# A graph-attention layer with residual and layer norm: table scores with stationary weights, another order on VectorE, and no filler matmuls in later rounds

## The chip, the core and the metric

The kernel runs on one core of a Trainium2 chip. The metric is the device time of one execution in microseconds (us), from the first to the last instruction with what lies around them. Lower is better.

## The reference

100,000 nodes with 128 features, 50,000 edges sorted by target node, 64 features per edge, 4 heads of 32.

```python
h = (x @ W_node).reshape(N, H, F)
e = (edge_attr @ W_edge).reshape(-1, H, F)
score = (h*a_src).sum(-1)[src] + (h*a_dst).sum(-1)[dst] + (e*a_e).sum(-1)
score = where(score >= 0, score, 0.2 * score)
alpha = softmax of score over the edges that share a dst     # per head
agg   = segment_sum(alpha[..., None] * h[src], dst)
out   = layernorm(x + agg / max(number of edges of the node, 1))
```

## The kernel before, in words

Everything is float32. Edges are cut into 391 tiles of 128, tiles into 13 groups of 32 (`GT`), and a group is worked through in 16 slots of two tiles (a pair). The engines run hand-written programs that are kept in step by semaphores. Nodes without an edge need only a layer norm, so `x` is first copied to a DRAM tensor `y` in ten pieces (L1001), the sums of the edges are added into `y`, and in the end `y` is normed in 25 chunks of 4096 rows.

**The table.** The score of a target node, `x @ w_dst`, 4 numbers per node, is kept for all nodes in SBUF (`q_all`, in the buffer `looked`). `x` comes in as 196 quads of 512 nodes (99 loads, L462). For a quad TensorE (PE) turns 4 blocks of 128x128 (`q_turn`, L649), ScalarE (ACT) copies the 512 columns to SBUF (`q_copy`, L968), and PE multiplies (`q_dot`, L660): each of the 4 blocks is loaded as the weights and `w_wide`, 96 columns of which 4 count, moves past it, so nodes lie on the partitions and 24 quads fill a bank. Then ACT stores the bank (`q_store`, L976). Four quads come first, and rounds 0 to 3 carry 12, 18, 26 and 136 quads in their slots.

**The rounds.** In round i three groups are under way: group i is gathered, turned (`turn`, L734 and L735), copied (L917) and projected (`project`, L762 and L769) to messages and scores; group i-1 goes through the softmax in 9 steps on VectorE (DVE), dealt to slots by `steps` (L1350), with 6 transposes on PE (`turns`); group i-2 is summed over edges of one target: `message` (L1335) multiplies by the weights, `expand` (L808, L811) transposes, ACT copies decays (L946, L947), `scan` (L1347) is a running sum on DVE, `back` (L819) transposes again, and `copy_z` (L955; for the first three groups `z_early`, L1357, on DVE) writes the sum. The first three groups (`KG`) fetch the score of the target by gathering its row. From group 3 on it is looked up in the table: `spread` (L691) on PE, `hot` (L1223) on DVE, `look_up` (L711) on PE against 8 table columns, and for 8 tiles at a time `pick` on DVE: a mask (L1229), a product (L1234) and a sum (L1246). The look-ups of group 3 have a stretch of their own after round 3, at whose start PE waits for the whole table (L855). It is followed by an addition for tiles whose nodes span more than 8 table columns (L878, L1390, L1021). Rounds 4 to 14 follow.

**Filler matmuls.** `busy(bank)` (L675) multiplies an identity by 384 columns into a bank that is overwritten next. It stands in `spread` for the look-ups of the stretch after round 3, and in `turn` from pair 64 (`MIXED`, group 4) on.

**GpSimd (POOL)** issues all indirect DMAs in order: gathers of source rows (L542) and of target rows (L547), and the writes of the sums to `y`: plain for the first 96 tiles (L566), adding for the other 295 (L570). After a block of 8 tiles it waits for the block before, raises `landed`, and gathers what now has room in `ring`. The ninth block's gathers wait for the last quad (L577).

**The end.** SyncE loads the 25 chunks in order into 4 buffers (L521). Chunk 0 waits for the last look-up and a softmax step (L513, L514), chunks 1 to 3 for `landed` to reach what frees their part of `ring` (L516), later ones for the store four before. ACT and DVE norm them, ACT stores.

## Time and profile before

| | us |
|---|---|
| median of 3 runs | 1628.51 |
| lowest, highest | 1624.43, 1629.47 |
| the profiled execution | 1621.46 |
| its span | 1619.7 |
| PE, weight loads, DVE busy | 992.6, 877.3, 758.4 |
| ACT, POOL busy | 755.1, 1032.8 |

No engine is busy over two thirds of the span, since stages with different limits follow each other. In rows of a group, busy time counts overlap once, and "mean ns" is the length of one record. A float32 matmul leaves two records, a transpose one. The granted TensorE clock is a share of 2.4 GHz.

### The profile page before, as it was taken

The page shows a single profiled execution, that of the slowest core. Times are in us where ns is not written, and L with a number is a line of the kernel's source. Part 1 is how long each engine was busy: PE and PEld are TensorE (multiplying, and loading weights), DVE is VectorE, ACT ScalarE, POOL GpSimd, SP SyncE. Part 2 cuts the span into 40 slices and gives each one's busy share as a digit, 9 for nine tenths or more (in the row PEclk, how much of TensorE's full clock was granted, in tenths as well). Part 3 has the DMA queues.
Part 4 walks back from the last instruction along what each step waited for, and adds up shares of the span by engine and source line. Part 5 has one row for each costly group of instructions (what it writes and reads, how often), then busy time and mean ns, then how long its engine had stood idle before and what let it go on. Part 6 is the DMA issues. An engine that isn't in the chain of part 4 may idle for free.

```text
span 1619.7 us, 23049 instructions
## 1 busy us (share of the span) xinstructions
PE 992.6 (61%) x7371; PEld 877.3 (54%) x7371; DVE 758.4 (47%) x2436; ACT 755.1 (47%) x2211; POOL 1032.8 (64%) x892
## 2 busy tenths in 40 slices
PE   3832169999999977788889889899873000000000
PEld 2732169999999865567778777777652000000000
DVE  6200002431112155446666666656667487778620
ACT  0310034555555400034555556556545497889821
POOL 7777771477554377776788878888888887730000
PEclk9765578999999999899999999989855555555555
DMA  7899994467676411122334334444364899999710
GB/s 206 292 339 344 326 331 132 149 175 228 210 222 201 128 51 52 53 66 47 72 57 69 55 56 66 52 61 44 35 171 56 269 344 375 375 374 370 321 56 41
DMA packets 149198, 278.20 MB, mean 172 GB/s; under 512 B 67220, under 2 KB 107704, under 8 KB 142032
## 3 DMA queue, kind: packets, MB, share of 16 engines
q1 hardware_dynamic: 83476, 116.75, 21.9%
q0 software_dynamic: 61136, 57.60, 20.9%
q10 hardware_dynamic: 4470, 102.40, 16.6%
q8 instruction: 62, 1.02, 0.3%
q14 instruction: 54, 0.44, 0.1%
HBM read 199.85 MB, written 128.02 MB: 202 GB/s over the span
## 4 chain that ended last, share of the span: by engine, by line
PE 48%; DMA 15%; DVE 13%; issue 7%; ACT 5%; POOL 5%; another core or an unknown queue 4%; SPq 0%; DVEq 0%; ACTq 0%
PE proj L660 10%; PE turned L675 6%; PE look L711 4%; PE mix L808 4%; PE proj L762 4%; DMA looked<-y 4%; DMA ring<-y 4%; DMA out_dram<-ring 3%; PE mix L811 3%; DVE st L1418 3%; PE look L649 3%; PE mix L649 2%; POOL y L570 2%; PE look L691 2%
## 5 line engine op out<-in xcount | busy, mean ns | idle before, releaser
L570 POOL DMA_INDIRECT y<-ring,put_col x295 | 465.1, 1577 | 109.2 <-issue 79.7
L542 POOL DMA_INDIRECT ring<-in_x_dram,src_col x391 | 378.5, 968 | 121.3 <-issue 118.9
L1347 DVE TENSOR_TENSOR_SCAN work<-decays,work,mix 128x256 f32<-128x256 f32 x195 | 143.8, 737 | 141.3 <-ACT decays L947 132.4
L660 PE MATMUL proj<-w_wide,s_add 128*128 128x96 f32 x1568 | 209.1, 278 | 1.2 <-ACT looked L976 1.2
L660 PEld LDWEIGHTS proj<-w_wide,s_add 128*128 128x128 f32 x1568 | 197.5, 198 | 2.4 <-issue 2.2
L917 ACT ACTIVATE work<-turned 128x384 f32<-128x384 f32 x195 | 95.8, 491 | 189.2 <-PE turned L735 185.9
L566 POOL DMA_INDIRECT y<-ring,put_col x96 | 93.8, 977 | 141.4 <-DVE ring L1357 118.5
L1054 ACT ACTIVATE ring<-ring,nbias,rstd 128x128 f32<-128x128 f32 x450 | 176.7, 479 | 7.5 <-ACT ring L1054 5.0
L675 PE MATMUL turned<-ident 128*128 128x384 f32 x394 | 171.7, 519 | 0.0
L946 ACT ACTIVATE decays<-wm 128x2 f32<-128x2 f32 x196 | 40.3, 205 | 234.3 <-PE mix L811 233.2
L1418 DVE BATCH_NORM_STATS2 st<-ring 128x6 f32<-128x128 f32 x576 | 113.1, 276 | 60.0 <-DMA ring<-y 60.0
L1223 DVE TENSOR_SCALAR work<-look,p_f 128x256 f32<-128x256 f32 x132 | 63.5, 481 | 148.0 <-PE look L691 145.6
L808 PE MATMUL mix<-ident,wm 128*128 128x128 f32 x391 | 86.6, 306 | 72.2 <-DVE ring L1335 34.2
L762 PE MATMUL proj<-w_all,work 128*128 128x132 f32 x782 | 128.6, 289 | 1.3 <-ACT work L917 1.3
L734 PE MATMUL turned<-ident,ring 128*128 128x128 f32 x391 | 79.6, 287 | 77.8 <-DMA ring<-in_x_dram,src_col 51.4
L955 ACT ACTIVATE ring<-mix,inv_deg 128x128 f32<-128x128 f32 x295 | 92.4, 364 | 67.1 <-PE mix L819 66.2
L734 PEld LDWEIGHTS turned<-ident,ring 128*128 128x128 f32 x391 | 55.8, 152 | 122.2 <-issue 53.9
L932 ACT ACTIVATE ring<-proj 128x256 f32<-128x256 f32 x196 | 75.2, 384 | 98.7 <-PE proj L769 88.2
L547 POOL DMA_INDIRECT ring<-in_x_dram,dst_col x96 | 93.0, 969 | 29.3 <-issue 29.3
L762 PEld LDWEIGHTS proj<-w_all,work 128*128 128x128 f32 x782 | 109.1, 200 | 2.4 <-ACT work L917 2.2
L711 PE MATMUL look<-looked,work 128*128 x656 | 94.0, 267 | 13.5 <-issue 10.3
L711 PEld LDWEIGHTS look<-looked,work 128*128 128x128 f32 x656 | 88.5, 196 | 21.6 <-issue 21.5
(254 smaller groups left out, 2004.0 us busy)
## 6 DMA issues: line engine op xcount, KB each, us to landing
y<-in_x_dram ACTq DMA_DIRECT2D x10, 5000.0 KB, 30.5
ring<-in_x_dram SPq DMA_DIRECT2D x97, 512.0 KB, 4.0
ring<-y SPq DMA_DIRECT2D x18, 2048.0 KB, 11.7
out_dram<-ring ACTq DMA_DIRECT2D x18, 2048.0 KB, 12.5
ef<-in_edge_attr_dram SPq DMA_DIRECT2D x24, 512.0 KB, 4.9
looked<-y SPq DMA_DIRECT2D x6, 2048.0 KB
out_dram<-looked ACTq DMA_DIRECT2D x6, 2048.0 KB
ring<-in_x_dram,src_col POOLq DMA_INDIRECT x391, 2.6
```

What stands on the lines that cost most here:

```text
L542: nc.gpsimd.indirect_dma_start(ring[:, cell(t), :], None, x, bass.IndirectOffsetOnAxis(ap=src_col[:, t:t + 1], axis=0)).then_inc(got[cell( ...
L570: nc.gpsimd.indirect_dma_start(y, bass.IndirectOffsetOnAxis(ap=put_col[:, t:t + 1], axis=0), ring[:, cell(t), :], None, compute_op=ALU.add ...
L660: ins = pe.matmul(q_psum[0:rows, a:a + WQ], q_work[n % 2][:, u * P:u * P + rows], w_wide[:], start=True, stop=True)
L675: pe.matmul(bank[:, 0:3 * P].rearrange("p (k e) -> p k e", k=3), ident[:], ident[:].unsqueeze(1).to_broadcast([P, 3, P]), start=True, stop ...
L711: ins = pe.matmul(look_at(o)[:, a:a + WIN * H], lo_hot[j % 2][:, u * P:(u + 1) * P], q_all[:, bass.ds(base, WIN), :].rearrange("p k h -> p ...
L734: pe.transpose(bank[:, u * P:(u + 1) * P], ring[:, cell(t), :], ident[:])
L762: pe.matmul(bank[:, u * HW:(u + 1) * HW], xT[b][:, u * P:(u + 1) * P], w_all[:], start=(u == 0), stop=False, skip_group_check=True)
L808: pe.transpose(bank[:, (2 + u) * P:(3 + u) * P], wm[g % 2][:, RR + 2 * m + u:RR + 2 * m + u + 1].to_broadcast([P, P]), ident[:])
L917: act.activation(xT[b], bank[:, 0:3 * P], ACT.Copy).then_inc(xT_full, 1)
L1054: act.activation(row, row, ACT.Identity, scale=rstd[b][0:n, r:r + 1], bias=nbias[b][0:n, r:r + 1]).then_inc(norm_act, 1)
L1347: dve.tensor_tensor_scan(zT[b][:, 0:n * P], decay[b][:, 0:n * P], mix_of(k)[:, 0:n * P], initial, ALU.mult, ALU.add).then_inc(scan_full, 1)
L1418: ins = dve.bn_stats(st[0:n, r, :], l_buf[b][0:n, r, :])
```

## The change

It has three parts.

**The table.** The weights are now `w_wide` itself, 128 columns of a 252 wide buffer that holds the 4 score columns in its middle. Quad i of a bank takes the window shifted by 4i, so its scores come out on partitions 4i to 4i+3, and the 512 columns of the copied quad move past in one matmul. 32 quads add into one bank. ACT copies the full bank to `q_sb` (`q_store`), PE transposes 4 blocks into one of the two quad banks (`q_back`), and ACT writes them to `q_all` in 4 copies (`q_place`). This takes one item in the rotation of the quad banks (`Q_ITEM`), one quad after the bank is full. There are 7 banks in place of 9. At the end PE waits for the last `q_place`.

**The fillers** in `turn` are gone; those in `spread` stay.

**VectorE in rounds 4 to 14.** A message is issued before the look-up mask and product; the look-up sum moves to the next slot, behind its `hot`; softmax step 6 moves from slot 12 to 11, step 8 from slot 14 to 15.

```diff
-    QG = 24
+    QG = P // H
     NQO = -(-NS // QG)
+    Q_ITEM = {}
+    Q_SPREADS = {}
+    for n in range(NS):
+        Q_ITEM[n] = n + len(Q_SPREADS)
+        if (n % QG == 1 and n > QG) or n == NS - 1:
+            Q_SPREADS[n] = len(Q_SPREADS)
...
             def q_dot(n):
-                pe.wait_ge(q_xT, n + 1)
-                if n % QG == 0 and n:
+                pe.wait_ge(q_xT, Q_ITEM[n] + 1)
+                i = n % QG
+                if i == 0 and n:
                     pe.wait_ge(q_out, n // QG)
-                rows = TAIL if n == NS - 1 else P
+                pe.matmul(q_psum[:], w_wide[:, WZ - H * i:WZ - H * i + P], q_work[n % 2], start=(i == 0),
+                          stop=(i == QG - 1 or n == NS - 1)).then_inc(q_mm, 1)
+
+            def q_back(n):
+                c, r = Q_SPREADS[n], Q_ITEM[n] + 1
+                pe.wait_ge(q_out, c + 1)
+                pe.wait_ge(q_xT, r - 1)
                 for u in range(4):
-                    a = (n % QG * 4 + u) * H
-                    ins = pe.matmul(q_psum[0:rows, a:a + WQ], q_work[n % 2][:, u * P:u * P + rows], w_wide[:],
-                                    start=True, stop=True)
-                ins.then_inc(q_mm, 1)
+                    ins = pe.transpose(q_bank[r % 2][:, u * P:(u + 1) * P], q_sb[:, u * P:(u + 1) * P], ident[:])
+                ins.then_inc(q_spread, 1)
...
                     if n == NS - 1:
                         q_dot(n)
+                    if n in Q_SPREADS:
+                        q_back(n)
...
-                if k >= MIXED:
-                    busy(bank)
...
-            pe.wait_ge(q_out, NQO)
+            pe.wait_ge(q_xT, Q_ITEMS)
...
             def q_store(c):
-                a, n = c * QG, min(QG, NS - c * QG)
-                act.wait_ge(q_mm, a + n)
...
+                act.wait_ge(q_mm, min(QG * (c + 1), NS))
+                if c:
+                    act.wait_ge(q_spread, c)
+                act.activation(q_sb[:], q_psum[:], ACT.Copy).then_inc(q_out, 1)
+
+            def q_place(n):
+                c, r = Q_SPREADS[n], Q_ITEM[n] + 1
+                k = min(QG, NS - c * QG)
+                act.wait_ge(q_spread, c + 1)
+                to = q_all[:, 4 * c * QG:4 * (c * QG + k), :].rearrange("p (q u) h -> p u q h", u=4)
+                of = q_bank[r % 2][:].rearrange("p (u q h) -> p u q h", u=4, h=H)
+                for u in range(4):
+                    ins = act.activation(to[:, u], of[:, u, 0:k, :], ACT.Copy)
+                ins.then_inc(q_xT, 1)
...
-            steps = {1: 0, 3: 1, 5: 2, 7: 3, 9: 4, 10: 5, 12: 6, 13: 7, 14: 8}
+            steps = {1: 0, 3: 1, 5: 2, 7: 3, 9: 4, 10: 5, 11: 6, 13: 7, 15: 8}
...
+                    if b >= 0 and s % 2 == 0 and s + 2 < pairs_of(b):
+                        message(b, s // 2 + 1)
                     if a < NG and (s > 0 or a > KG + 1) and s <= pairs_of(a) and j - 1 in OCT_END:
-                        pick(oct_of(j - 1))
+                        pick_mask(oct_of(j - 1))
+                        pick_mult(oct_of(j - 1))
+                        summed = oct_of(j - 1)
+                    elif summed is not None:
+                        pick_sum(summed)
+                        summed = None
                     if s_ < NG and s in steps:
                         softmax(s_, steps[s])
-                    if b >= 0 and s % 2 == 0 and s + 2 < pairs_of(b):
-                        message(b, s // 2 + 1)
```

PE in a slot of round 3, where a bank of the table is full. Before, two quads are:

```order
L649 MATMUL look<-ident,ring 128x128 x4
L660 MATMUL proj<-w_wide,s_add 128x96 x4
L649 MATMUL mix<-ident,ring 128x128 x4
L660 MATMUL proj<-w_wide,s_add 128x96 x4
L808 MATMUL mix<-ident,wm 128x128 x2
```

After, around the return of a full bank:

```order
L659 MATMUL look<-ident,ring 128x128 x4
L668 MATMUL proj<-s_add,w_wide 128x512
L659 MATMUL mix<-ident,ring 128x128 x4
L668 MATMUL proj<-s_add,w_wide 128x512
L676 MATMUL look<-ident,q_sb 128x128 x4
L823 MATMUL mix<-ident,wm 128x128 x2
```

Four matmuls of 96 columns became one of 512, and once in 32 quads four more transposes (L676) stand behind a quad's matmul.

ACT at the same kind of place (the copy of a quad is L968 before and L983 after). Before:

```order
L968 ACTIVATE s_add<-look 128x512
L976 ACTIVATE looked<-proj 128x384
L968 ACTIVATE s_add<-mix 128x512
L968 ACTIVATE s_add<-look 128x512
```

After:

```order
L983 ACTIVATE s_add<-mix 128x512
L991 ACTIVATE q_sb<-proj 128x512
L983 ACTIVATE s_add<-look 128x512
L1000 ACTIVATE looked<-mix 128x32x4 x4
L983 ACTIVATE s_add<-look 128x512
```

One store of 384 columns became one of 512 and, a quad later, four copies of 128.

DVE in slots 12 and 13 of round 4 (the look-up's one-hot is L1223 before and L1245 after, the sum L1246 and L1273, softmax step 6 begins with `c_den`, step 7 with `s_inv`). Before:

```order
L1229 TENSOR_TENSOR mask<-rel_col,k_f 128x64
L1234 TENSOR_TENSOR picked<-look,mask 128x256
L1246 TENSOR_REDUCE s_dst<-picked 128x32
L1316 TENSOR_TENSOR c_den<-stage,c_fac 128x1
L1317 SCALAR_TENSOR_TENSOR s_run<-s_first,c_den,s_den 128x128
L1318 SCALAR_TENSOR_TENSOR s_tot<-s_neg,s_run 128x128
L1223 TENSOR_SCALAR work<-look,p_f 128x256
L1321 RECIPROCAL s_inv<-s_tot 128x128
```

After:

```order
L1349 SCALAR_TENSOR_TENSOR s_run<-s_first,c_den,s_den 128x128
L1350 SCALAR_TENSOR_TENSOR s_tot<-s_neg,s_run 128x128
L1245 TENSOR_SCALAR work<-look,p_f 128x256
L1250 TENSOR_TENSOR mask<-rel_col,k_f 128x64
L1258 TENSOR_TENSOR picked<-look,mask 128x256
L1245 TENSOR_SCALAR work<-look,p_f 128x256
L1273 TENSOR_REDUCE s_dst<-picked 128x32
L1353 RECIPROCAL s_inv<-s_tot 128x128
```

The sum went from ahead of slot 13's one-hot to between that one-hot and softmax step 7; step 6 went ahead of the mask.

## Rows read from the trace of the kernel before

**Rows 1.** Page, part 2: busy tenths of 40 slices.
```profile
PE   3832169999999977788889889899873000000000
POOL 7777771477554377776788878888888887730000
```
**Rows 2.** SyncE's waits, 1100 to 1290: who waited, us in total, times, longest.
```profile
SPq L519 <- POOLq L575: 78.9, 1, 78.9
SPq L513 <- PE look L711: 45.5, 1, 45.5
```
**Rows 3.** SyncE's timeline: the loads of chunk 0 and of chunks 1 to 3.
```profile
1198.35 0.35 SPq L521 DMA_DIRECT2D looked<-y  x1
1199.34 81.15 SPq L521 DMA_DIRECT2D ring<-y  x3
```
**Rows 4.** The chain that ended last: the load of the last chunk.
```profile
1520.27 44.89 DMA looked<-y
```
**Rows 5.** Busy times by window: PE, PEld, DVE, ACT, POOL, clock, DMA share, GB/s.
```profile
360.00:561.00 201.00, 199.08 (x1816) 197.11 (x1814) 32.93 (x87) 100.87 (x218) 104.40 (x110) 1.00 0.67 203
561.00:738.00 177.00, 143.21 (x869) 108.37 (x870) 91.32 (x227) 23.18 (x78) 133.08 (x138) 0.96 0.20 55
747.50:1279.60 532.10, 422.33 (x2940) 353.46 (x2938) 339.46 (x869) 299.26 (x1024) 436.97 (x312) 0.88 0.44 71
```
**Rows 6.** POOL's timeline: start, us, what, idle before and its releaser.
```profile
560.92 1.42 POOL L566 DMA_INDIRECT y<-ring,put_col  x1 [12.68 <-DVE ring L1357]
...
737.06 0.95 POOL L542 DMA_INDIRECT ring<-in_x_dram,src_col  x1 [0.30 <-issue]
747.53 1.64 POOL L570 DMA_INDIRECT y<-ring,put_col  x1 [9.52 <-ACT ring L955]
```
**Rows 7.** The chain through a store of the table, in round 3.
```profile
369.72 0.44 PE look L649 x4
370.15 0.88 PE proj L660 x8
...
371.06 0.50 ACT looked L976
...
371.69 1.10 PE proj L660 x8
```
**Rows 8.** Groups of instructions: count, busy us, mean ns, idle before.
```profile
L675 PE MATMUL turned<-ident 128*128 128x384 f32 x394 | 171.7, 519 | 0.0
L968 ACT ACTIVATE s_add<-look 128x512 f32<-128x512 f32 x98 | 58.6, 598 | 81.3 <-PE look L649 81.3
L925 ACT ACTIVATE work<-turned 128x256 f32<-128x256 f32 x48 | 18.2, 379 | 10.3 <-PE turned L744 10.3
```
**Rows 9.** The chain in round 4's last slot.
```profile
743.03 0.65 PE turned L675 x2
743.68 0.22 PE turned L734 x2
...
744.00 0.45 PE proj L762 x4
744.46 0.12 PE proj L769 x2
```
**Rows 10.** The chain from 694 to 748, shares by line.
```profile
by line: PE look L711 15.1%; PE turned L675 14.4%; PE proj L762 9.4%; issue 8.6%; PE look L691 7.4%; DVE work L1223 6.2%; PE turned L734 4.8%; PE proj L878 4.7%; PE proj L769 2.5%; PE turned L735 2.4%; DVE s_inv L1321 1.6%; DVE s_add L1390 
```
**Rows 11.** Groups on DVE.
```profile
L1335 DVE TENSOR_TENSOR ring<-ring,wm 128x512 f32<-128x512 f32 x98 | 66.2, 676 | 0.3
L1246 DVE TENSOR_REDUCE s_dst<-picked 128x32 f32<-128x256 f32 (+1 forms) x37 | 22.5, 609 | 5.4
L1328 DVE COPY wm<-stage 128x192 f32<-128x192 f32 x13 | 4.5, 349 | 8.1 <-PE stage L793 8.1
```
**Rows 12.** Windows where the last rounds run without fillers (columns as in rows 5).
```profile
1168.00:1215.60 47.60, 33.67 (x135) 24.73 (x134) 31.78 (x77) 21.94 (x84) 39.98 (x26) 0.50 0.60 156
1219.20:1222.50 3.30, 1.68 (x12) 1.26 (x12) 2.13 (x5) 1.70 (x8) 2.69 (x3) 1.00 0.47 45
```

More of the change, by code:

```diff
@@ L45, in gnn_residual_layernorm @@
     CELLS = 2 * KE
-    QG = 24
+    QG = P // H
     NQO = -(-NS // QG)
+    Q_ITEM = {}
[4 more added lines that the diff above has]
+            Q_SPREADS[n] = len(Q_SPREADS)
+    assert NS % QG != 1 and len(Q_SPREADS) == NQO
+    Q_ITEMS = NS + NQO
     XB = 4
@@ L146, in gnn_residual_layernorm @@
         w_all = sb("w_all", [P, D + H])
-        WQ = 96
+        WZ = P - H
         w_dst = sb("w_dst", [P, H])
-        w_wide = sb("w_wide", [P, WQ])
+        w_wide = sb("w_wide", [P, WZ + P])
+        q_sb = sb("q_sb", [P, 4 * P])
         w_edg = sb("w_edg", [P, 2, H])
@@ L320, in gnn_residual_layernorm @@
         q_out = sem("q_out")
+        q_spread = sem("q_spread")
         y_done = sem("y_done")
@@ L641, in q_turn @@
             def q_turn(n):
-                c = n // 2
+                c, r = n // 2, Q_ITEM[n]
                 if n % 2 == 0:
                     pe.wait_ge(x_in[c % XB], 16 * (c // XB + 1) + (16 if n + 2 == NS else 0))
-                if n >= 2:
-                    pe.wait_ge(q_xT, n - 1)
+                if r >= 2:
+                    pe.wait_ge(q_xT, r - 1)
                 rows = TAIL if n == NS - 1 else P
                 for u in range(4):
-                    ins = pe.transpose(q_bank[n % 2][:, u * P:u * P + rows],
+                    ins = pe.transpose(q_bank[r % 2][:, u * P:u * P + rows],
                                        x_buf[0:rows, c % XB, 4 * (n % 2) + u, :], ident[0:rows, 0:rows])
@@ L966, in q_copy @@
                     act.wait_ge(q_mm, n - 1)
-                rows = TAIL if n == NS - 1 else P
+                rows, r = TAIL if n == NS - 1 else P, Q_ITEM[n]
                 act.activation(q_work[n % 2].rearrange("p (u e) -> p u e", u=4)[:, :, 0:rows],
-                               q_bank[n % 2][:].rearrange("p (u e) -> p u e", u=4)[:, :, 0:rows],
+                               q_bank[r % 2][:].rearrange("p (u e) -> p u e", u=4)[:, :, 0:rows],
                                ACT.Copy).then_inc(q_xT, 1)
             def q_store(c):
-                a, n = c * QG, min(QG, NS - c * QG)
-                act.wait_ge(q_mm, a + n)
-                whole = n if a + n < NS else n - 1
-                ins = act.activation(q_all[:, 4 * a:4 * (a + whole), :].rearrange("p k h -> p (k h)"),
-                                     q_psum[:, 0:whole * 4 * H], ACT.Copy)
-                if whole < n:
-                    ins = act.activation(q_all[0:TAIL, 4 * (a + whole):4 * (a + n), :].rearrange("p k h -> p (k h)"),
-                                         q_psum[0:TAIL, whole * 4 * H:n * 4 * H], ACT.Copy)
-                ins.then_inc(q_out, 1)
+                act.wait_ge(q_mm, min(QG * (c + 1), NS))
[11 more added lines that the diff above has]
+                ins.then_inc(q_xT, 1)
             def q_quads(quads):
@@ L989, in q_quads @@
                         q_store(NQO - 1)
+                    if n in Q_SPREADS:
+                        q_place(n)
             piece = N // 10
@@ L1111, in _ @@
                 link(dve.tensor_reduce(to, wtmp.rearrange("k (h f) -> k h f", h=H), AX.X, ALU.add))
[L1112 removed]
+            fork(dve.tensor_copy(w_wide[:, WZ:P], w_dst[:]))
             fork(dve.tensor_copy(w_edg[0:DE, 0, :], w_ea[0:DE, :]))
@@ L1224, in hot, with pick_mask, pick_mult @@
                                   ALU.is_equal).then_inc(hot_full, 1)
-            def pick(o):
-                tiles = OCT_TILES[o]
-                n, v = len(tiles), tiles[0]
+            def pick_mask(o):
+                n, v = len(OCT_TILES[o]), OCT_TILES[o][0]
                 fork(dve.tensor_tensor(mask[:, 0:n, :], rel_col[:, v:v + n].unsqueeze(2).to_broadcast([P, n, WIN]),
                                        k_f[:].unsqueeze(1).to_broadcast([P, n, WIN]), ALU.is_equal))
+            def pick_mult(o):
+                n = len(OCT_TILES[o])
                 dve.wait_ge(look_full, OCT_END[o] + 1)
@@ L1238, in pick, with pick_sum @@
                 dve.sem_inc(look_free, 1)
+            def pick_sum(o):
+                n, v = len(OCT_TILES[o]), OCT_TILES[o][0]
                 if o < UPOCT:
@@ L1246, in pick @@
                     fork(dve.tensor_reduce(to, picked[:, 0:n].rearrange("p n k h -> p n h k"), AX.X, ALU.add))
+            def pick(o):
+                pick_mask(o)
+                pick_mult(o)
+                pick_sum(o)
             def runs(g):
@@ L1404, in _ @@
                         hot(j)
+                    if b >= 0 and s % 2 == 0 and s + 2 < pairs_of(b):
+                        message(b, s // 2 + 1)
                     if a < NG and (s > 0 or a > KG + 1) and s <= pairs_of(a) and j - 1 in OCT_END:
-                        pick(oct_of(j - 1))
+                        pick_mask(oct_of(j - 1))
[3 more added lines that the diff above has]
+                        pick_sum(summed)
+                        summed = None
                     if s_ < NG and s in steps:
                         softmax(s_, steps[s])
-                    if b >= 0 and s % 2 == 0 and s + 2 < pairs_of(b):
-                        message(b, s // 2 + 1)
                 if s_ < NG:
```

2 lines of the change are left out of this document (1 added, 1 removed).

## The prediction

> **What bounds the kernel now.** I read the page's slices first, then who waits for whom on SyncE and POOL, then the chain that ended last, then windows by stage. The slices show two plateaus [rows 1]: PE at 8 or 9 tenths from slice 7 to 29, and POOL at 7 or 8 tenths from slice 20 to 34. POOL's 8 is its full pace: each indirect DMA is followed by 0.30 us of "issue". So from 500 us on two engines look full, and the question is which of them the end hangs on.
>
> SyncE answers it. Chunk 0 of the layer norm is loaded when the look-ups are done, chunks 1 and 2 at once behind it, and then SyncE waits 78.9 us for POOL's `landed` [rows 2]; chunk 3 is issued at about 1280 [rows 3]. From there to 1520.3, where chunk 24 is issued, 21 chunks follow each other at 11.4 us, and the rest of the span belongs to the last, small chunk (its load alone takes 44.9) [rows 4]. Nothing in that part changes. So the end is POOL's 39th block plus 340 us.
>
> What sets POOL? From 747.5 to 1279.6 it is busy 437.0 us with 312 instructions, which with 0.30 us after each is 530.6 of 532.1 [rows 5]: it has no gap in which a faster PE would help. From 561 to 738 it is the same, 133.1 plus 138 times 0.30, or 174.5 of 177.0. Between the two stand 9.5 us in which it waits for the first sum of group 3, and before 561 a wait of 12.7 us for a sum that comes when round 3 ends [rows 6]. Hence only two things move the end: when round 3 ends (561), and when the first sum of group 3 is there (747.5), and the second helps only until 9.5 less 0.3, so 9.2 us, are used up.
>
> **Part 1, the table (sets 561).** From 360 to 561 PE is busy 199.1 of 201.0 us while ACT is at half [rows 5]: round 3 with its 136 quads is PE's own pace. A quad costs 0.44 for the transposes and 0.87 for the multiplication, a store of a bank 0.50 on ACT, behind which the next multiplication takes 1.10 in place of 0.87 [rows 7].
> - The new matmul moves 512 columns in two passes. The trace has none, but a filler moves 384 in two passes in 0.65 [rows 9], so 512 take 0.65 x 512/384 = 0.87. Before it was 0.87. That part brings nothing: eight weight loads were hidden behind eight short passes, and the array's column time now takes their place. An error of 0.01 would be 1.4 us over the stage.
> - Four more transposes for each of 7 banks, 6 of them in the full stretch: 6 x 0.44 = 2.6 us more.
> - The store grows from 384 to 512 columns, 0.50 to 0.60 (a 512-column copy takes 598 ns) [rows 8], 5 times with the next multiplication waiting: +0.5.
> - The four copies of `q_place`: 256 columns take 379 ns and 512 take 598, so 128 take some 0.27, together 1.1 us. They stand ahead of the next quad's copy on ACT, and PE's `q_turn` two items on waits for them. Cover is one quad of PE, 1.31 us, against 1.1 plus hand-overs; I take 0.2 short, 5 times: +1.0.
> - The last bank has no cover: after the last quad PE waits for the store (0.60 and about 0.14 to hand over): +0.75. Its `q_place` lies beside the last `project` and the wait for a message.
>
> Sum +4.9, say +5. The lower end is 0 (everything hidden but the transposes, and those against shorter stalls). The upper end is full exposure of store and copies, 6 x (0.44 + 0.74 + 1.1) less 5 x 0.43 of today's stall = +11.5.
>
> **Part 2, the fillers (sets 747.5).** PE's path from 694 to 748 has 14.4% in L675, so 7.8 of 54 us, 12 fillers of 0.65 [rows 9, 10]. Five more of the 17 there lie beside DVE's softmax steps already and bring nothing. The other 115 or so lie after 747.5, where POOL doesn't wait for PE; their 75 us shorten PE's rounds and not the kernel.
>
> **Part 3, DVE's order.** In round 4 no message is yet to be moved. The look-up sum (609 ns) [rows 11] now stands ahead of softmax steps 2, 4 and 7. On steps 2 and 7 PE waits and the path runs through them: +1.2. The last softmax copy goes to slot 15, so at round 4's end behind the last `spread` come one-hot 0.48, copy 0.35 and message 0.68 with hand-overs, 1.6 us, while PE has only the rest of `turn` and `project`, 0.22 + 0.45 + 0.12 and one transpose more, 0.9, to do without the filler [rows 9, 11]: the filler had covered just this, and its loss leaves 0.7. In later rounds the order helps, under POOL's cover.
>
> Parts 2 and 3: -7.8 + 1.2 + 0.7 = -5.9. Bounds: 0 (every filler's room is taken by a wait on DVE) and -9.2 (POOL's slack).
>
> **Sum.** +4.9 - 5.9 = -1. The profiled execution took 1621.46 with a span of 1619.7, so 1620.5; the median of the runs is 7 us above that execution, and I carry the difference over: 1628.5 - 1 = 1627.5, say 1627.
>
> **The clock** is the term that could undo this, since the fillers are real matmuls. In the last two rounds, which have no `turn` and so no filler, PE does little but transposes; there the granted clock is 0.50 (the lower level, 1.2 GHz) for 47.6 us with PE busy 33.7 of them, and then 1.00 from 1219.2 on, behind the same kind of work [rows 12]. In rounds 5 to 12 PE would still have projections and look-ups, and at the lower clock it would be fuller than in that stretch. So I expect short falls that mend themselves, like those behind the 0.96 of the window from 561 to 738 [rows 5], not a lasting one.
> By the Trainium skill, "TensorE: Matmul & The Clock Gate", Part 4 (PE-mode transpose), transposes don't count as TensorE activity in the way that matmuls do, so that without fillers the higher clock may not come. Here the trace agrees in part: 47.6 us at 0.50 with transposes, but a rise out of them as well. What it would make is rival C.
>
> **Rivals.**
> A. The table costs more than round 4 gives back (slower). Mechanism: `q_place` sits in front of ACT's quad copies and PE stalls at each of the six returns in the full stretch. For it: ACT runs its queue in order, and PE has two banks only. Against: ACT is at half load there. Price: +11.5 - 5.9 = +5.6, and with a round 4 that gives only 3 us, +8.5: 1637. It decides from about 1.8 us a return on.
> B. Round 4 gives all of its slack and the table is near neutral: 0 to +1 and -9.2, so -8: 1620. For it: 17 fillers make 11 us, more than the 9.2 there are. Against: the path's pieces on DVE and the moved sum [rows 10, 11].
> C. The clock stays at the lower level after the fillers (slower). A slot's PE work without filler, 21 passes of 0.11 (two of L734 take 0.22 [rows 9]), is about 2.2 us and doubles to 4.4; so a round of 16 grows by 16 x 2.2 less the 16 fillers' 10.4, 25 us. The 8 rounds between 745 and chunk 0's load at 1198.4 [rows 3] then take 200 us more, and chunk 0 waits for the look-ups [rows 2]; of the 81 us between chunk 1 and chunk 3 all but the 34 that three chunks need are slack, 47. Price some +150: 1778. It costs nothing while a round grows by under 6 us. Against: the rise at 1219.2 [rows 12].
> D. PE's rounds and not POOL set the end. Then 115 x 0.65 = 75 us go: 1550. For it: PE's slices stand at 8 and 9. Against: POOL's 530.6 of 532.1 us.
>
> **How the numbers follow.** Forecast (within 5 us of the sum) 0.47, A 0.17, B 0.25, C 0.05, D 0.06. About 0.3%, 4.9 us, is what a measurement of this kernel tells from no change. Faster: B, D and nothing of the forecast, less a part of B that stays under the bound, 0.30. Slower: A and C with an edge of the forecast, 0.24. Same: 0.46. The range from 1614 to 1640 takes in A and B with their bounds (-9.2 with a table stage 5 us better than summed; +11.5 with a round 4 that gives nothing) and leaves out C and D.
>
> **What would show it.** In the profile after: PE still full from 360 to some 565 and a quad at 1.3 us; each return of a bank 0.9 us or more; the first adding write about 1 us from 747.5, with POOL's wait before it down from 9.5 to about 4; POOL without gaps behind it; PE's plateau some slices shorter and chunk 0's load some 50 us before 1198, with no gain from that; chunk 3's load within a few us of 1280. Wrong would be: the clock at 0.50 over whole rounds (C), gaps between POOL's writes after 800 (D), or a multiplication of 512 columns far from 0.87.

## The result and the profile after

| | before | after |
|---|---|---|
| median of 12 runs, us | 1627.76 | 1633.35 |
| lowest to highest | 1617.45 to 1632.41 | 1627.72 to 1642.92 |
| span of the profiled execution | 1619.7 | 1625.9 |

The ratio is 1.0059, with a 95% interval from 1.0035 to 1.0084: 9.6 us slower by it (0.0059 x 1627.8; the medians alone differ by 5.6), where I had forecast 1 us faster. A second measurement of the same kernel, beside another set of runs of before, gave 1.0081 [1.0055, 1.0107].

The page of the kernel after, busy tenths and granted clock in 40 slices:

```profile
PE   3832279999999887787777787787740000000000
PEclk9765579999999999888999999999555555555555
```

PE's plateau is thinner and ends a slice earlier, where the forecast had some slices, and its busy time fell from 992.6 to 924.8 us; the weight loads fell from 877.3 to 744.2. Neither brought anything. The windows of the kernel after, in the columns of [rows 5] (length, PE, weight loads, DVE, ACT, POOL, clock, DMA share, GB/s; x counts instructions): round 3 from the 60th quad on, the look-up stretch, and round 4 up to the first adding write:

```profile
344.26:558.89 214.63, 210.89 (x1098) 136.47 (x1097) 35.68 (x91) 109.50 (x250) 113.41 (x118) 0.99 0.70 201
558.89:693.74 134.85, 106.12 (x615) 78.44 (x614) 70.95 (x171) 8.21 (x32) 99.94 (x104) 0.95 0.19 52
693.74:749.13 55.39, 44.86 (x282) 41.70 (x281) 24.44 (x67) 18.92 (x60) 30.98 (x33) 0.78 0.24 59
```

The same three of before:

```profile
351.85:562.71 210.86, 208.34 (x1898) 206.08 (x1897) 35.84 (x92) 105.79 (x229) 112.13 (x117) 1.00 0.68 205
562.71:697.81 135.10, 106.01 (x618) 78.35 (x616) 71.03 (x171) 8.22 (x33) 100.93 (x106) 0.95 0.19 52
697.81:747.53 49.72, 44.51 (x308) 36.19 (x309) 24.37 (x67) 18.75 (x58) 30.75 (x33) 1.00 0.26 66
```

Round 3 is 3.8 us longer, the look-up stretch the same, and round 4, which was to be 5.9 shorter, is 5.7 longer, at a mean clock of 0.78 where before had 1.00. What lies ahead of the 60th quad was 7.6 us shorter in this execution. That is most likely chance: the 60th quad comes at 344.3 here and at 348.7 in a second profile of the same kernel, and over all profiles it scatters from 344.3 to 356.1, with the new table and without. Two waits of POOL in the kernel after (start, us, what, idle before and its releaser). The first answers to the 9.52 of [rows 6]; the second stands late in the later rounds and has nothing like it in the kernel before:

```profile
748.84 1.73 POOL L580 DMA_INDIRECT y<-ring,put_col  x1 [14.73 <-ACT ring L970]
```

```profile
1240.76 1.55 POOL L580 DMA_INDIRECT y<-ring,put_col  x1 [4.62 <-issue]
```

Round 4 in pieces, after: the start of the round, the piece between the two falls of the clock, and then the two stretches at the lower clock themselves:

```profile
693.70:713.60 19.90, 13.81 (x101) 11.48 (x100) 9.94 (x27) 7.22 (x20) 15.05 (x16) 0.99 0.18 52
727.30:737.50 10.20, 6.52 (x58) 6.24 (x56) 6.26 (x18) 3.77 (x12) 5.29 (x6) 0.99 0.19 47
713.60:727.30 13.70, 13.30 (x67) 13.13 (x67) 4.18 (x13) 4.16 (x14) 10.34 (x12) 0.51 0.39 90
737.50:747.70 10.20, 9.89 (x48) 9.61 (x49) 2.91 (x6) 2.84 (x10) 0.00 (x0) 0.51 0.23 51
```

and the start of round 4 before:

```profile
697.80:713.60 15.80, 14.24 (x88) 10.68 (x89) 7.13 (x20) 5.51 (x14) 12.14 (x13) 1.00 0.18 54
```

Before, PE is busy 14.24 of the first 15.8 us and stays at 1.00. After, without the fillers and with more waits on DVE, it is busy 13.81 of the first 19.9 us, and then the clock stands at half (1.2 GHz) for 13.7 us. It is back at 1.00 for 10.2 us, of which PE is busy 6.52, and then at half again for 10.2: 23.9 us in all. In those 23.9 us it is busy 23.2: it has become the engine that the others wait for. The chain of waits of the kernel after shows it in one slot at full clock and one at half (start, us, what):

```profile
704.08 0.47 PE look L728 x4
704.84 0.48 DVE work L1245
...
716.53 0.89 PE look L728 x4
717.42 0.48 PE look L708 x2
717.90 0.43 PE turned L749 x2
...
718.54 0.88 PE proj L777 x4
```

At full clock the path goes from a look-up of 0.47 us to DVE. At half the look-up takes 0.89, the projection 0.88 for 0.45 [rows 9], and DVE isn't on the path in this slot. In both stretches PE is nearly full before the clock comes back to 1.00.

### The profile page after: what moved, and what is told of

It is laid out like the page before. It is cut to its first block, busy times and chain, and to the rows that moved or that the text cites. A ratio compares the mean times of both kernels' runs of the same rounds, so it can differ in the third digit from the quotient of the medians.

```text
span 1625.9 us, 20261 instructions
## 1 busy us (share of the span) xinstructions
PE 924.8 (57%) x5959; PEld 744.2 (46%) x5959; DVE 758.8 (47%) x2436; ACT 735.9 (45%) x2236; POOL 1032.5 (64%) x892
## 4 chain that ended last, share of the span: by engine, by line
PE 44%; DMA 15%; DVE 15%; issue 8%; POOL 7%; ACT 5%; another core or an unknown queue 4%; SPq 0%; DVEq 0%; ACTq 0%; POOLq 0%
PE proj L668 10%; PE look L728 5%; POOL y L580 4%; PE mix L823 4%; DMA looked<-y 4%; DMA ring<-y 3%; DMA out_dram<-ring 3%; PE proj L777 3%; PE turned L692 3%; DVE st L1456 3%; PE mix L826 3%; PE look L659 2%; PE mix L659 2%; PE look L708 2%
## 5 line engine op out<-in xcount | busy, mean ns | idle before, releaser
L668 PE MATMUL proj<-s_add,w_wide 128*128 128x512 f32 x392 | 207.8, 613 | 2.1 <-ACT q_sb L991 2.1
L777 PEld LDWEIGHTS proj<-w_all,work 128*128 128x128 f32 x782 | 117.8, 206 | 34.0 <-issue 30.8
L749 PE MATMUL turned<-ident,ring 128*128 128x128 f32 x391 | 81.4, 292 | 77.8 <-DMA ring<-in_x_dram,src_col 52.5
L1245 DVE TENSOR_SCALAR work<-look,p_f 128x256 f32<-128x256 f32 x132 | 63.5, 481 | 116.9 <-PE look L708 115.6
L728 PE MATMUL look<-looked,work 128*128 x656 | 97.6, 273 | 32.5 <-DVEq L1262 21.6
L728 PEld LDWEIGHTS look<-looked,work 128*128 128x128 f32 x656 | 92.3, 203 | 40.5 <-issue 40.4
L983 ACT ACTIVATE s_add<-look 128x512 f32<-128x512 f32 x98 | 58.6, 598 | 68.9 <-PE look L659 68.9
L834 PE MATMUL mix<-ident,work 128*128 128x128 f32 x391 | 86.6, 307 | 5.4 <-DVE work L1379 5.1
```

Source lines behind the costliest of these rows:

```text
L668: pe.matmul(q_psum[:], w_wide[:, WZ - H * i:WZ - H * i + P], q_work[n % 2], start=(i == 0), stop=(i == QG - 1 or n == NS - 1)).then_inc(q_ ...
L728: ins = pe.matmul(look_at(o)[:, a:a + WIN * H], lo_hot[j % 2][:, u * P:(u + 1) * P], q_all[:, bass.ds(base, WIN), :].rearrange("p k h -> p ...
L749: pe.transpose(bank[:, u * P:(u + 1) * P], ring[:, cell(t), :], ident[:])
L777: pe.matmul(bank[:, u * HW:(u + 1) * HW], xT[b][:, u * P:(u + 1) * P], w_all[:], start=(u == 0), stop=False, skip_group_check=True)
```

## The experiments

Lengths are of one profiled execution of each kernel, in us, cut as above; "half" is the time in that part at a granted clock of 0.50 (twice the part that the mean clock lacks to 1.00, times the length, gives about the same: 2 x 0.22 x 55.4 = 24.4 for after's 23.9). Ratios are to the kernel before on the same chip; a dash is a kernel that ran once. The names are explained in the sections below.

| kernel | ratio | round 3 | look-up stretch (half) | round 4 (half) |
|---|---|---|---|---|
| before | | 210.9 | 135.1 (13.7) | 49.7 (0) |
| after | 1.0059 | 214.6 | 134.8 (14.5) | 55.4 (23.9) |
| h3: after again | 1.0081 | 213.6 | 136.3 (17.1) | 55.4 (23.9) |
| e1: after, all fillers | 1.0049 | 214.5 | 138.9 (21.9) | 52.5 (3.4) |
| e2: after, fillers in round 4 | 1.0039 | 214.6 | 135.2 (14.5) | 52.4 (3.4) |
| e3: before, no fillers | 1.0036 | 210.9 | 136.8 (17.1) | 49.2 (10.2) |
| e4: before, new table | 1.0014 | 214.5 | 138.9 (21.8) | 49.8 (0) |
| e5: before, new order | 1.0066 | 210.9 | 141.4 (30.7) | 52.4 (3.4) |
| f1: e4, no return | – | 210.0 | 133.8 (10.2) | 49.5 (0) |
| f2: before, smaller fillers | – | 210.9 | 128.5 (0) | 49.7 (6.8) |
| f3: before, fillers in idle places | – | 210.9 | 136.8 (23.5) | 47.7 (3.8) |
| f4: before, order from round 5 | – | 210.9 | 135.1 (13.7) | 49.5 (0) |
| g1: before, look-up fillers | 0.9979 | 210.9 | 132.2 (6.8) | 49.7 (0) |
| g2: g1 and f3 | 0.9940 | 210.9 | 128.5 (0) | 47.3 (0) |
| g3: after, both of g2's fillers | 0.9992 | 213.6 | 131.8 (6.8) | 49.1 (3.4) |
| h1: e5 and g1's fillers | 0.9982 | 210.9 | 128.8 (0) | 50.9 (0) |
| h2: g2, f4's order, none later | 0.9969 | 210.9 | 131.8 (6.8) | 46.3 (0) |

Round 3 has time at half only in after and e2 (2.6 us) and in e1 and e4 (some 2 us), at its very end. Among the kernels with the whole new table it takes 214.5 to 214.6 in these four and 213.6 in h3 and g3, where it has none.

### The three parts one by one

My theory after the result: the missing fillers let the clock fall in round 4. The rivals: the new order alone costs it, or the table does.

**e1**, all fillers back in the kernel after:
```diff
+                if k >= MIXED:
+                    busy(bank)
```


> The changed kernel with the fillers back in every turn of pair 64 on; the new table and the new DVE order stay. Theory 1 (the lower clock in round 4 ate what the fillers' room should have given): the clock stays at 1.00 in round 4, the stretch from the first spread to the first adding write falls from 190.2 us back to 184 to 187, round 3 keeps its +4 us, and the time is 1.001 to 1.004 of before. Theory 2 (the new order on DVE made round 4 longer, and the clock is a bystander): the stretch stays at 189 to 192 although the clock is 1.00, and the time is 1.006 or more of before.

Measured 1630.94 us against 1623.44, ratio 1.0049 [1.0016, 1.0082]. The stretch from the first spread to the first adding write took 191.4 us, above the 184 to 187 of my theory: of its two parts the look-up stretch was long (138.9, with 21.9 at half), in which this edit changes next to nothing. Only the second part, round 4, can be held against the theory.

**e2**, the fillers of round 4 alone:
```diff
+                if MIXED <= k <= PAIR0[KG + 2]:
+                    busy(bank)
```


> The changed kernel with fillers in round 4's turns alone (17 of them), none later. Theory 1: as with all fillers back, first adding write 184 to 187 us behind the first spread, since later fillers have no part in it; 1.001 to 1.004 of before. Theory 2: 189 to 192 us and 1.006. If PE's later rounds did pace the end, this would be some 20 us or more faster than the kernel with all fillers; I expect no difference beyond 3 us.

Measured 1628.60, ratio 1.0039 [1.0008, 1.0071]. With fillers round 4 takes 52.4 and 52.5, 3.0 less than without (55.4 in both profiles of the changed kernel), and the half clock is down to 3.4 us. So taking out work made the round longer. Here the kernel e1:

```profile
704.21:756.75 52.54, 46.44 (x309) 37.59 (x310) 24.18 (x67) 18.76 (x58) 30.81 (x33) 0.97 0.25 62
```

It is still 2.7 over before, and e1 and e2 can't be told apart, so the fillers of the later rounds show no effect.

**e3**, no fillers in `turn`, nothing else:
```diff
-                if k >= MIXED:
-                    busy(bank)
```


> The kernel before with its fillers in turn taken out, and nothing else changed. Theory 1: the granted clock falls to 0.50 in round 4 for 10 us or more, the stretch from the first spread to the first adding write is 186 to 191 us against 184.8 before, the time 1.001 to 1.004 of before. Theory 2 (fillers out is a gain, the order is the loss): the stretch is 179 us, the time 0.996 to 0.998.

Measured 1626.51, ratio 1.0036 [0.9998, 1.0073], an interval that just takes in no change.

```profile
702.52:751.67 49.15, 38.57 (x281) 35.25 (x280) 24.69 (x67) 18.95 (x60) 32.01 (x34) 0.90 0.26 68
```

Round 4 gains 0.5 us where I had put 7.8. PE's busy time falls by 5.9 (44.51 to 38.57), but it has 10.2 us at the lower clock, and the path has moved in part to DVE: its hot columns (L1223 before) have 8.9% of the chain there for 5.8% before, and "issue" 10.3% for 8.3%.

**e4**, the new table with the old order and fillers:
```diff
+                pe.matmul(q_psum[:], w_wide[:, WZ - H * i:WZ - H * i + P], q_work[n % 2], start=(i == 0),
+                          stop=(i == QG - 1 or n == NS - 1)).then_inc(q_mm, 1)
```


> The kernel before with the new table alone: fillers and DVE order as before. Theory 1: round 3 takes 214 to 215 us in place of 210.9, all behind it unchanged, the time 1.002 to 1.003 of before. Theory 2 says the same of round 3. A rival for the table, that its return copies cost nothing and the front of the kernel (333.6 us in place of 340.9 from the first quad to quad 60 in the one profile) really gained from it, gives a front near 334 here and 0.996 to 0.999; if the front is chance it scatters by several us over these four profiles whatever the table is.

Measured 1626.15, ratio 1.0014 [0.9986, 1.0041]. Round 3 is 3.7 us longer, and no difference can be told in the time.

**e5**, the new order of DVE alone:
```diff
-            steps = {1: 0, 3: 1, 5: 2, 7: 3, 9: 4, 10: 5, 12: 6, 13: 7, 14: 8}
+            steps = {1: 0, 3: 1, 5: 2, 7: 3, 9: 4, 10: 5, 11: 6, 13: 7, 15: 8}
...
+                    if b >= 0 and s % 2 == 0 and s + 2 < pairs_of(b):
+                        message(b, s // 2 + 1)
...
+                        summed = oct_of(j - 1)
+                    elif summed is not None:
+                        pick_sum(summed)
+                        summed = None
```


> The kernel before with the new DVE order alone (all rounds, fillers and table as before). From the addition to the first adding write 52.4 us in place of 49.7, the rest as before, chunk 0 some 10 to 20 us earlier without effect: 1.000 to 1.003 of before. If the shorter later rounds were worth anything at the end, it would be below 0.998.

Measured 1633.68, ratio 1.0066 [1.0033, 1.0100] over 7 runs: as much as the whole change, where I had expected 1.000 to 1.003. In its profile round 4 has +2.7, as expected, and the look-up stretch +6.3: 141.4 us with 30.7 at half, though the order of that stretch isn't touched. The three parts add up to 0.0116, twice the 0.0059 of the whole; with intervals of some 0.003 to either side of each, that alone may be scatter.

### What a table return and a filler cost

**f1**, the table of e4 with the bank stored as it is (the copies lie in the wrong layout; the four transposes and the four small copies of a bank are left out):
```diff
-                act.activation(q_sb[:], q_psum[:], ACT.Copy).then_inc(q_out, 1)
+                act.activation(q_all.rearrange("p k h -> p (k h)")[:, 4 * P * c:4 * P * c + w], q_psum[:, 0:w],
+                               ACT.Copy).then_inc(q_out, 1)
```


> The table alone, without its return: q_back and q_place are left out, and the store writes the bank to the table as it is (so the scores stand in the wrong places). Its time is only read for round 3. If the return is what the table costs: round 3 (quad 60 to the first spread) is 210.5 to 211.5 us, as before (210.9), against 214.5 with the return. If the matmul of 512 columns or the larger store costs: it stays at 212.5 or more.

Measured 1620.98 us (before, beside it, 1627.14). Round 3 is 210.0, so the returns make all of the cost: 3.6 us against the 213.6 of h3 and g3, which like f1 have no time at half there, and 4.5 against e4, which has some 2. The quad of the kernel after, and a return:

```profile
400.02 0.61 ACT q_sb L991
400.62 0.14 issue
400.76 1.10 PE proj L668 x2
401.86 0.44 PE look L676 x4
...
402.73 0.44 PE mix L659 x4
403.16 0.86 PE proj L668 x2
404.02 0.44 PE look L659 x4
404.46 0.86 PE proj L668 x2
```

A multiplication takes 0.86 us with the weights stationary; eight passes of 96 columns with a weight load each took 0.88 [rows 7]. PE goes straight on after the return's transposes, so `q_place` doesn't stall it there.

**f2**, fillers of a third of the size in round 4:
```diff
+                pe.matmul(bank[:, 0:128], ident[:], ident[:, 0:128], start=True, stop=True)
...
+                if MIXED <= k <= PAIR0[KG + 2]:
+                    busy_small(bank)
```


> The kernel before with fillers of 128 in place of 384 columns in round 4, full ones later. Each is 0.22 in place of 0.65 us. If the clock holds at 1.00 the stretch from the addition (L878) to the first adding write goes from 49.7 to some 45 us (12 x 0.43 less); if it falls, it is 48 to 51 us with 7 us or more at 0.50. I give the first 0.5.

Measured 1607.96. Round 4 stays at 49.7, with 6.8 us at half; 12 times 0.43 us less on PE would have been 5.2. How much of that the clock took, and how much had no room on the path anyhow, this run doesn't tell. Part of the low time comes from its look-up stretch, 128.5 us with no time at half, and the kernel ran once.

**f3**, round 4's fillers moved to places where PE waits for DVE:
```diff
-                if k >= MIXED:
+                if k > PAIR0[KG + 2]:
...
+                        if i == KG + 1:
+                            pe.wait_ge(xT_full, PAIR0[a] + s)
+                            busy(turned_of(PAIR0[a] + s + 1))
```


> The kernel before, with round 4's fillers moved: none in turn, and one ahead of each of the six softmax transposes, where PE waits for DVE anyway; full fillers later as before. Theory: the clock fell in round 4 of the changed kernel in just these waits. If that is so, the clock holds, and the stretch from the addition to the first adding write goes from 49.7 to 42 to 45 us; if the sparse slots between count as well, the clock falls for 3 us or more and it is 45 to 50 us.

Measured 1623.02. Round 4 is 47.7, which is 2.0 less than before and above the 42 to 45 I had expected with the clock held. Its 3.8 us at half were carried in from the stretch before it; after them it stays at 1.00. So the fillers' room on the path is nearer 2 than 7.8 us.

**f4**, the new order from round 5 on only:
```diff
+                    if i == KG + 1:
+                        if s > 0 and j - 1 in OCT_END:
+                            pick(oct_of(j - 1))
+                        if s in steps_4:
+                            softmax(s_, steps_4[s])
+                        continue
```


> The kernel before with the new DVE order from round 5 on, the old one in round 4. The stretch from the addition to the first adding write is 49.7 us as before (52.4 with the new order in round 4, in two profiles), so the order costs only in round 4; PE's rounds behind it are 10 us or more shorter, and nothing of that is seen in the time from the first adding write to chunk 3 (532 us).

Measured 1623.63. Round 4 is 49.5 as before; chunk 0's load is issued at 1177.6 and not at 1198.4 [rows 3], and from the first adding write to chunk 3's load it takes 531.3 us, for 532.6 before. PE's later rounds are 24.5 us shorter (426.3 us from the first adding write to chunk 0's load, for 450.8) and nothing comes of it.

### The look-up stretch

By then the profiles had shown something I hadn't looked for: the length of the look-up stretch follows its time at half, in kernels that don't differ there but for one or two fillers of `turn` at its end. 128.5 us go with 0 (f2), 133.8 with 10.2 (f1), 136.8 with 17.1 (e3) and 141.4 with 30.7 (e5); f3 is off this line, 136.8 with 23.5. The next kernels are meant to hold the clock there. Rival: the stretch only scatters, and fillers change nothing.

**g1**, one more filler in each slot of the stretch, ahead of `expand`, where PE waits for DVE:
```diff
                     back(KG - 1, s - 1)
+                    pe.wait_ge(hot_full, UNITS[s][0])
+                    for _ in range(1):
+                        busy(turned[(UNITS[s][0] + 1) % 2])
```


> The kernel before with one more filler per slot of the look-up stretch, ahead of expand, where PE waits for DVE. Seven profiles so far had 0 to 23 us of this stretch at the lower clock, and its length followed: 128.5 us with none, 133.8 with 10, 138.9 with 22. If the clock there is what scatters, this one has 0 to 3 us at the lower clock and 128 to 131 us; POOL's wait before its first adding write shrinks from 9.5 to 2 to 4 us, and the time is 0.994 to 0.997 of before. If the filler gets in the way instead, the stretch is 134 us or more without the lower clock and the time is 1.000 or more.

Measured 1621.24 against 1625.57, ratio 0.9979 [0.9952, 1.0005]. It falls short of what I expected: 6.8 us at half for 0 to 3, a stretch of 132.2 for 128 to 131, and an interval that takes in no change.

**g2**, g1 and f3 together:
```diff
+                    pe.wait_ge(hot_full, UNITS[s][0])
+                    for _ in range(1):
+                        busy(turned[(UNITS[s][0] + 1) % 2])
...
+                        if i == KG + 1:
+                            pe.wait_ge(xT_full, PAIR0[a] + s)
+                            busy(turned_of(PAIR0[a] + s + 1))
```


> The same, and in round 4 no filler in turn but one ahead of each of the six softmax transposes. Round 4 alone (from the addition to the first adding write) should be 44 to 46 us in place of 49.7, but POOL's 9.2 us of slack are then nearly or wholly used, so that the time is 0 to 2 us under the run with the look-up filler alone: 0.993 to 0.996 of before.

Measured 1613.81, ratio 0.9940 [0.9912, 0.9968]: the fastest against before, and faster than both kernels of this case. Its look-up stretch and round 4:

```profile
561.91:690.37 128.46, 109.05 (x644) 78.23 (x644) 71.03 (x171) 8.19 (x32) 95.87 (x100) 1.00 0.19 52
690.37:737.64 47.27, 39.54 (x296) 32.93 (x295) 25.62 (x70) 19.50 (x61) 35.94 (x38) 1.00 0.29 75
```

In the look-up stretch PE is busy 3.0 us more than before (109.05 for 106.01) and the stretch is 6.6 us shorter. POOL has no wait left at the first adding write:

```profile
737.36 1.70 POOL L570 DMA_INDIRECT y<-ring,put_col  x1 [0.30 <-issue]
```

so the bound of 9.2 us that the prediction read off POOL is used up: round 3, the look-up stretch and round 4 together take 386.6 us for 395.7, 9.1 less, and by the ratio the kernel is 9.8 us faster (0.006 x 1625.6). As round 4 alone g2 misses the 44 to 46 that I had expected, by 1.3.

**g3**, the whole change with both of these fillers:
```diff
+                    pe.wait_ge(hot_full, UNITS[s][0])
...
+                        if i == KG + 1:
+                            pe.wait_ge(xT_full, PAIR0[a] + s)
+                            busy(turned_of(PAIR0[a] + s + 1))
```


> The changed kernel, with fillers only in places where PE waits: one per slot of the look-up stretch, one ahead of each softmax transpose of round 4. Theory (the lower clock in round 4 is what turned the forecast's gain into a loss): no lower clock in round 4, from the addition to the first adding write 46 to 49 us in place of 55.4; round 3 stays at 214.5. Time 0.996 to 0.999 of before. If the order on DVE or the table were the larger cost, round 4 stays above 52 us and the time at 1.003 or more.

Measured 1623.20, ratio 0.9992 [0.9972, 1.0012]. Round 4 is 49.1 for 55.4, with 3.4 us at half where I had expected none:

```profile
699.68:748.83 49.15, 40.59 (x294) 33.95 (x294) 24.32 (x68) 18.82 (x59) 33.23 (x36) 0.97 0.27 69
```

So fillers in idle places give back 6.3 us there. They don't make the change a gain. Against g2, which has the same fillers in the kernel before, it is 9.4 us slower by the medians; the profiles show 2.7 in round 3, 1.9 in round 4 and 3.4 in the look-up stretch, where g3 stood at half for 6.8 us and g2 didn't. So with the time at half nearly gone round 4's loss is gone too, while the table and the order keep their price. The 3.4 us in the look-up stretch belong to neither by any run here.

### The order once more, and the best of all parts

**h1**, e5 with g1's fillers:
```diff
+                    pe.wait_ge(hot_full, UNITS[s][0])
+                    for _ in range(1):
+                        busy(turned[(UNITS[s][0] + 1) % 2])
```


> The new DVE order in all rounds with one more filler per slot of the look-up stretch; fillers in turn and the table as before. If the order costs only its 2.7 us in round 4: look-up stretch 128 to 132 us, from the addition to the first adding write 52.4, and 2 to 4 us slower than the old order with the same fillers, so 0.999 to 1.001 of before. If early stores cost 4 us each time or the order costs elsewhere: 1.003 or more.

Measured 1618.58 against 1620.03, ratio 0.9982 [0.9956, 1.0008], as g1 without the order, and a little faster than the 0.999 to 1.001 that I expected. Its round 4 is at full clock, and there the order costs 1.2 us:

```profile
689.90:740.83 50.93, 44.76 (x308) 36.31 (x309) 24.27 (x67) 18.75 (x58) 35.49 (x37) 1.00 0.27 71
```

Round 4 of e5 is the same program and took 52.4 with 3.4 us at half. So whether the clock falls in it differs from one execution to another, or depends on what went before.

**h2**, g2 with f4's order and no fillers from round 5 on:
```diff
-                if k >= MIXED:
+                if False:
```


> The run with the fillers of the look-up stretch and of round 4's waits (0.994 of before), plus the changed kernel's two late parts: the new DVE order from round 5 on and no filler in turn at all; table as before. PE ends some 30 us earlier and chunk 0 is loaded at 1155 to 1165 us. If POOL sets the end and early stores cost nothing: 0.993 to 0.995, no different from the run without the late parts. If the early stores cost POOL 4 us: 0.996 to 0.998. If PE's later rounds had any part in the end, 0.990 or less.

Measured 1613.56, ratio 0.9969 [0.9942, 0.9996]. Its round 4 is the shortest, 46.3, and chunk 0 is loaded at 1159.3; it is not better than g2 (the intervals overlap). The ratio lies in the range that I had given to early stores that cost POOL 4 us, but its profile has no such wait, and from the first adding write to chunk 3's load it takes 531 us. The interval can't tell the two. The order and the missing fillers of the later rounds bring no gain that can be told.

**h3**, the changed kernel once more and with no edit, for the scatter of its profile:


> The changed kernel once more. If the lower clock in round 4 is its own and no chance: 15 us or more at the lower clock between the addition and the first adding write and 54 us or more there again, round 3 at 214.6, and 1.003 to 1.009 of before. The front, 333.6 us in its first profile, should be within 338 to 346 as in most others. If the lower clock there was chance, it is 0 to 5 us and the time below 1.003.

Measured 1630.32, ratio 1.0081 [1.0055, 1.0107], with round 4 as in the first profile: 55.4 us, mean clock 0.78.

```profile
698.60:754.10 55.50, 44.96 (x281) 41.80 (x280) 24.26 (x67) 18.86 (x60) 30.03 (x32) 0.78 0.22 58
```

## Why the prediction was wrong, point by point

**What failed** is part 2, the fillers, with the paragraph on the clock behind it: "I expect short falls that mend themselves". They do mend themselves, after 13.7 and 10.2 us, but the two of round 4 lie on the path that the end hangs on. Round 4 was to be 5.9 us shorter and was 5.7 longer. Three errors stand in it:
- The fillers' share of the path was taken as their worth. 12 x 0.65 = 7.8 us stood on the chain [rows 10], but behind each the next wait was on DVE. With the clock held, their room is 2.4 (g2) to 3.4 us (h2), and without that 0.5 (e3).
- The clock was given no price inside the likeliest case. Rival C looked for it only in rounds 5 to 12, where POOL has slack, at +150; it came in round 4. From g2 and h2 (46.3 to 47.3), and 1.2 for the order, I estimate that round 4 would have taken 47.5 to 48.5 at full clock. It took 55.4, so 23.9 us at half cost some 7 to 8 us, about 0.3 us for each. By the forecast it would have been 43.8.
- The paragraph misread the trace behind [rows 12]. The clock is not "1.00 from 1219.2 on": it is back at 0.50 at 1225.9 and stays there. The "rise out of them" that spoke against rival C was one of 6.8 us. The window behind it, in the kernel before:

```profile
1226.00:1229.30 3.30, 2.33 (x11) 1.83 (x11) 1.59 (x4) 1.05 (x4) 2.84 (x2) 0.50 0.44 40
```

By the Trainium skill, "TensorE: Matmul & The Clock Gate", Part 4 (PE-mode transpose), transposes don't count as TensorE activity in the way that matmuls do. The runs agree in the direction: with full-sized fillers in round 4, in `turn` or in idle places, it has 0 to 3.8 us at half, without them 10.2 to 23.9. But the stretches that fell also hold projections and look-ups, which are matmuls, and no run here takes the transposes apart from them.

By the profiles the fillers' removal is worth +3.0 us (after's 55.4 less the 52.4 of e2) where the sum had −7.8 and the 0.7 for their lost cover. By the ratios, 1.0059 against e2's 1.0039 and e1's 1.0049, the sign is the same, but the intervals overlap: the time of the whole kernel doesn't show this term, round 4 in the profiles does.

**The fillers behind 747.5** were to shorten PE's rounds by their 75 us and to bring chunk 0's load some 50 us forward. It came 33 us sooner. Without them alone (e3) PE's rounds from the first adding write to chunk 0's load are 6.9 us shorter, and the order alone (f4) makes 24.5. First the kernel before, then e3:

```profile
747.53:1198.35 450.82, 395.64 (x2828) 334.49 (x2826) 288.70 (x685) 251.63 (x879) 369.06 (x269) 0.94 0.40 55
```

```profile
751.40:1195.33 443.93, 349.42 (x2594) 323.43 (x2593) 288.46 (x686) 230.75 (x879) 363.06 (x265) 0.87 0.41 55
```

By the mean clocks of 0.94 and 0.87, some 54 and 115 us of these stood at half. So there is something of rival C in these rounds too, far from its 200 us, and POOL's cover hides it.

**The table** went as written in its mechanism: 0.86 us a multiplication where the forecast had 0.87, so nothing gained, and the returns the cost. The sum was +4.9. With no time at half in round 3 it costs 2.7 (h3, g3); the 3.7 to 3.8 of the other profiles hold 2 to 2.6 us at half, a term that the sum didn't have. e4's ratio 1.0014 is 2.3 us, and can't be told from none. The copies of `q_place` don't stall PE at the return shown above, where the sum had +1.0. Rival A's mechanism, the +11.5, is out. That its price, 1634 to 1637, lies near the time measured is luck: it came by another road.

**DVE's order.** The +1.2 is what h1's one profile shows at full clock. In e1, e2 and e5 the same move gives +2.7, with 3.4 us at half. I had priced the order and the fillers apart, and both leave PE more time in which it isn't busy in the same round: alone they give 10.2 and 3.4 us at half, together 23.9. One correction to my description of the change: `steps` also serves rounds 1 to 3, so softmax steps 6 and 8 moved there as well; round 3 shows nothing of it (210.9 in e5).

**What sets the end.** POOL, as forecast, and rival D is out: with PE's rounds up to 34.6 us shorter (416.2 us to chunk 0's load in after, 418.4 in h2, for 450.8) the stretch from the first adding write to chunk 3's load keeps its 531 to 534 us in all profiles but two. e5's took 536.5, and after's own 536.8:

```profile
1165.02 0.35 SPq L531 DMA_DIRECT2D looked<-y  x1
```

```profile
SPq L529 <- POOLq L585: 117.8, 1, 117.8
```

Chunk 0's load comes 33 us sooner than in [rows 3], and SyncE waits 117.8 us for POOL in place of 78.9 [rows 2].

**The rest of the loss.** Round 3's 2.7 to 3.8 and round 4's 5.7 make 8.4 to 9.5 us, against 9.6 and 13.1 by the two ratios. What the second has beyond it may be the waits of POOL further on, 4.62 us in after, 4.45 in e5, 2.25 in h3; in after it begins 2.1 us after the second store of a layer norm chunk is issued. e1, e2, f4, g3, h1 and h2 have no such wait, though their chunk 0 comes early as well; it may depend on where the stores fall. This was read from traces, not tried. Open, too, is why e3 and e5 alone measure 5.8 and 10.7 us over before by the ratio (e3 with an interval that takes in 0) when their profiled round 4 says −0.5 and +2.7: the profiles hold one execution each, and the look-up stretch of e5 with its 30.7 us at half can be chance or a part of it.

## What to carry to other kernels

Before filler matmuls are taken out, ask at each place whether PE waits there for another engine: put there they cost nothing that showed here (g2), and with them taken away the clock may fall in a stretch that is on the path, even where PE looks busy. An item's share of the chain is the most that its removal can give; what is late next decides how much. And removing weight loads that hide behind the array's column time (877 to 744 us busy here) gave nothing: compare the time of one whole step, 0.88 and 0.86, not busy time.

## What the runs showed of the hardware that I had not expected

- The lower clock costs a mixed stretch far less than a factor of two, and far more than nothing: 0.3 us for each us in round 4, and 0.35 to 0.52 in the look-up stretch (136.8 less 128.5 over 23.5 in f3; 133.8 less 128.5 over 10.2 in f1; the other profiles without fillers added there lie between).
- The kernel before was already losing to it: 13.7 us at half in the look-up stretch, in a window whose 0.96 I had read as harmless [rows 5]. That share differs from profile to profile and with it the length of the stretch. Fifteen more fillers there in places where PE waits, 9.8 us by the 0.65 of [rows 9], came with 0 us at half in g2 and h1 and with 6.8 in g1, g3 and h2, and 10.2 to 30.7 in all others but f2, which had 0 without them.
- Fillers of 128 columns in round 4 left 6.8 us at half in the one profile of f2, where those of 384 left none in before, e4, f1, f4 and g1, and the round had the same length with both.
- POOL's indirect writes stood still for 4.6 us from 1236.1 on with no wait on any engine's result; ACT had issued stores of 2048 KB at 1223.6 and 1234.0. In that time the DMA engines were busy to 0.97. That these fall together is all that the trace shows.
